# A four-layer graph network: the dense layers' products with the weights, norm, residual and stores done body by body amid the sums of the following body

## The edit

A class `Folded` does a body's transposes, copies, products with the weights and outputs in two parts (4 and 3 tiles) through a single bank. TensorE runs the four pieces of body i - 1 after the slots 1 to 4 of body i (counted from 0), those of the last body after the sums. VectorE and ScalarE do the output behind the body's aggregate. In layer 1 the norm, the scaling, the split for layer 2 and the reciprocal root of the degree follow per body, and TensorE no longer waits for the last body's rows between the layers. In the first convolution the scaled rows and their column maximum are made per body, in the second the body's rows of `X` are stored by the queue that loads the slots. The loops over bodies of these three stages are unrolled, and the additions to a spare semaphore that stood behind waits on registers are gone there. Buffers that now live longer (`U`, `UD`, the maxima) are allocated by the caller, and the low-fp16 rows of layer 2 share the memory of `y1`. The diff, cut to its core:

```diff
+class Folded:
+    PARTS = ((0, 4), (4, RING))
+    def __init__(self, k, bank, src, w, ready, eng, finish):
+        self.k, self.bank, self.src, self.w, self.ready, self.eng, self.finish = k, bank, src, w, ready, eng, finish
+    def piece(self, b, r):
+        if r in (1, 3):
+            self.transposes(b, r // 2)
+        if r in (2, 4):
+            self.products(b, r // 2 - 1)
+    def transposes(self, b, h):
+        k, pe, n = self.k, self.k.pe, 2 * b + h
+        j0, j1 = self.PARTS[h]
+        pe.wait_ge(self.ready.sem, self.ready.at(b + 1))
+        if n:
+            pe.wait_ge(k.lin_out.sem, k.lin_out.at(n))
+        for j in range(j0, j1):
+            t = pe.transpose(self.bank[0:D, (j - j0) * P:(j - j0 + 1) * P], self.src[:, RING * b + j, :], k.ident[:])
+        t.then_inc(k.lin_tr.sem, 1)
+    def copy(self, b, h):
+        k, a, n = self.k, self.k.a, 2 * b + h
+        j0, j1 = self.PARTS[h]
+        a.wait_ge(k.lin_tr.sem, k.lin_tr.at(n + 1))
+        if n >= 2:
+            a.wait_ge(k.lin_mm.sem, k.lin_mm.at(n - 1))
+        a.activation(k.aT[h][0:D, 0:(j1 - j0) * P], self.bank[0:D, 0:(j1 - j0) * P], ACT.Copy).then_inc(k.lin_copied.sem, 1)
+    def products(self, b, h):
+        k, pe, n = self.k, self.k.pe, 2 * b + h
+        j0, j1 = self.PARTS[h]
+        pe.wait_ge(k.lin_copied.sem, k.lin_copied.at(n + 1))
+        for j in range(j1 - j0):
+            t = pe.matmul(self.bank[:, j * D:(j + 1) * D], k.aT[h][0:D + 1, j * P:(j + 1) * P], self.w[0:D + 1, 0:D],
+                          start=True, stop=True)
+        t.then_inc(k.lin_mm.sem, 1)
+    def output(self, b, h):
+        k, n = self.k, 2 * b + h
+        j0, j1 = self.PARTS[h]
+        self.eng.wait_ge(k.lin_mm.sem, k.lin_mm.at(n + 1))
+        self.finish(slice(RING * b + j0, RING * b + j1),
+                    self.bank[:, 0:(j1 - j0) * D].rearrange("p (t d) -> p t d", d=D)).then_inc(k.lin_out.sem, 1)
+    def last(self):
+        for r in range(1, 5):
+            self.piece(BODIES - 1, r)
...
+            if i:
+                folded.piece(i - 1, r)
+    def sync(self, ended=None):
         k, sp = self.k, self.k.sp
         sp.wait_ge(k.done.sem, k.done.at(0))
-        with sp.Fori(0, BODIES // 2) as p:
-            self.loads(p, 0)
-            self.loads(p, 1)
-        self.loads(BODIES // 2, 0)
-    def tensor(self, u_last):
-        with self.k.pe.Fori(0, BODIES // 2) as p:
-            self.products(p, 0, u_last)
-            self.products(p, 1, u_last)
-        self.products(BODIES // 2, 0, u_last)
+        for i in range(BODIES):
+            self.loads(i // 2, i % 2)
+            if ended and i >= 2:
+                ended(i - 2)
+        if ended:
+            ended(BODIES - 2)
+            ended(BODIES - 1)
+    def tensor(self, u_last, folded):
+        for i in range(BODIES):
+            self.products(i, u_last, folded)
+        folded.last()
...
+        folded = Folded(k, bank, k.T, k.wl[0], k.agg, v,
+                        lambda t, out: v.tensor_tensor(k.X[:, t, :], out, k.X[:, t, :], ALU.add))
...
                 v.tensor_tensor(k.T[:, tiles, :], num, k.H[:, tiles, :], ALU.add).then_inc(k.agg.sem, 1)
+                v.wait_ge(k.deg_sqrt.sem, k.deg_sqrt.at(i + 1))
+                v.reciprocal(k.rc[:, tiles], k.rc[:, tiles]).then_inc(k.deg_rec.sem, 1)
+                folded.output(i, 0)
+                folded.output(i, 1)
+                v.wait_ge(k.lin_out.sem, k.lin_out.at(2 * i + 2))
+                norm.center(i)
+                norm.variance(i)
+                norm.scale(i)
+                v.wait_ge(k.deg_rec.sem, k.deg_rec.at(i + 1))
+                begin(k, i)
+                v.wait_ge(k.hi.sem, k.hi.at(i + 1))
+                v.tensor_tensor(k.T[:, tiles, :], k.T[:, tiles, :], Ua[:, tiles, 0:D], ALU.subtract).then_inc(k.res.sem, 1)
...
+        def scalar_sums():
+            for i in range(BODIES):
                 for j in range(RING):
                     a.wait_ge(k.free.sem, k.free.at(RING * i + j + 1 - RING))
                     a.wait_ge(k.done.sem, k.done.at(RING * i + j + 1))
                     a.activation(lo[:, j, :, :], halves(ps[j])[:, :, 1, :], ACT.Copy, scale=1.0 / LO).then_inc(k.low.sem, 1)
+                tiles = tiles_of(i)
+                a.wait_ge(k.deg0.sem, k.deg0.at(i + 1))
+                a.sqrt(k.rc[:, tiles], k.rc[:, tiles]).then_inc(k.deg_sqrt.sem, 1)
+                folded.copy(i, 0)
+                folded.copy(i, 1)
+                norm.square(i)
+                norm.deviation(i)
+                a.wait_ge(k.begun.sem, k.begun.at(i + 1))
+                a.activation(Ua[:, tiles, 0:D], k.T[:, tiles, :], ACT.Copy).then_inc(k.hi.sem, 1)
+                a.wait_ge(k.res.sem, k.res.at(i + 1))
+                a.activation(Ua[:, tiles, D:2 * D], k.T[:, tiles, :], ACT.Copy, scale=LO).then_inc(k.u_ready.sem, RING)
...
-        vector(), scalar(), tensor(), blocks.sync()
-        for x in (v, a, pe, k.pool):
-            x.wait_ge(k.agg.sem, k.agg.at(BODIES))
+            blocks.tensor(k.lo2, folded)
+        scalar(), vector(), scalar_sums(), tensor(), blocks.sync()
+        for x in (v, a, k.pool):
+            x.wait_ge(k.u_ready.sem, k.u_ready.at(TILES))
         norm.end()
+        folded.end()
...
-        degree_columns(k, UNIT)
-        with ExitStack() as first:
-            lin = Linear(k, first, "l1", k.T, w, D, True, add_to_x(k))
...
-            for e in (v, a, pe):
-                e.wait_ge(k.u_ready.sem, k.u_ready.at(TILES))
-                e.wait_ge(k.part.sem, k.part.at(0))
+        degree_columns(k, UNIT, rc_is_there=True)
...
             v.tensor_tensor(k.T[:, tiles, :], z[:], over(scale[:, tiles], D), ALU.mult).then_inc(k.agg.sem, 1)
+            vector_end(i)
...
                 a.activation(lo[:, j, :], ps[j][:, D:2 * D], ACT.Copy, scale=1.0 / LO).then_inc(k.low.sem, 1)
+            scalar_end(i)
...
     for e in (v, a, k.pe, k.pool):
-        e.wait_ge(k.agg.sem, k.agg.at(BODIES))
+        e.wait_ge(k.lin_out.sem, k.lin_out.at(2 * BODIES))
...
+        folded = Folded(k, bank, k.T, k.wl[1], k.agg, a, lambda t, out: a.activation(k.H[:, t, :], out, ACT.Relu))
+        def vector_end(b):
+            t = tiles_of(b)
+            v.wait_ge(k.lin_out.sem, k.lin_out.at(2 * b + 2))
+            v.tensor_tensor(UD2[:, t, :], k.H[:, t, :], over(k.dinv[:, t], D), ALU.mult).then_inc(k.scaled.sem, 1)
+            v.wait_ge(k.scaled.sem, k.scaled.at(b + 1))
+            v.tensor_reduce(high[:, b, :], UD2[:, t, :].rearrange("p k d -> p d k"), AX.X, ALU.max).then_inc(k.high_s.sem, 1)
+        def scalar_end(b):
+            for h in range(2):
+                folded.copy(b, h)
+                folded.output(b, h)
+        gcn_sums(k, Blocks(k, ps, U, 2 * D), ps, lo, z, UD, k.dinv_out, None, folded, vector_end, scalar_end)
...
-            v.tensor_tensor(UD[:], k.H[:], over(k.dinv[:], D), ALU.mult).then_inc(k.high_s.sem, 1)
-            v.wait_ge(k.high_s.sem, k.high_s.at(1))
-            v.tensor_reduce(high[:], UD[:].rearrange("p k d -> p d k"), AX.X, ALU.max).then_inc(k.high_s.sem, 1)
+            v.wait_ge(k.high_s.sem, k.high_s.at(0))
+            v.tensor_reduce(high[:], highs[:].rearrange("p b d -> p d b"), AX.X, ALU.max).then_inc(k.high_s.sem, 1)
...
+        folded = Folded(k, bank, k.T, k.wl[2], k.agg, v, lambda t, sums: v.scalar_tensor_tensor(
+            k.X[:, t, :], sums, 0.0, k.X[:, t, :], ALU.max, ALU.add))
+        def vector_end(b):
+            folded.output(b, 0)
+            folded.output(b, 1)
+        def scalar_end(b):
+            folded.copy(b, 0)
+            folded.copy(b, 1)
+        def store(b):
+            n = RING - 1 if b == BODIES - 1 else RING
+            sp.wait_ge(k.lin_out.sem, k.lin_out.at(2 * b + 2))
+            sp.dma_start(out[RING * b * P:(RING * b + n) * P, :].rearrange("(k p) f -> p k f", p=P),
+                         k.X[:, RING * b:RING * b + n, :]).then_inc(k.x_out.sem, 16)
+            if n < RING:
+                sp.dma_start(out[NODES - LAST:NODES, :], k.X[0:LAST, TILES - 1, :]).then_inc(k.x_out.sem, 16)
+        gcn_sums(k, Blocks(k, ps, U, 2 * D), ps, lo, z, UD, k.dinv, unit, folded, vector_end, scalar_end, store)
+        sp.wait_ge(k.x_out.sem, k.x_out.at(16 * (BODIES + 1)))
...
-        linear(k, "l3a", k.T, k.wl[1], D, True, k.a, relu_to_h(k))
...
-        linear(k, "l3b", k.T, k.wl[2], D, True, k.v, relu_add_to_x(k))
-    store_x(k, out)
```

More of the change, by code:

```diff
@@ L363, in linear, with end @@
         lin.end()
+class Folded:
[40 more added lines that the diff above has]
+            self.piece(BODIES - 1, r)
+    def end(self):
+        k = self.k
+        for s in (k.lin_tr, k.lin_copied, k.lin_mm, k.lin_out):
+            s.base += 2 * BODIES
 def project(k):
@@ L1056, in loads, with products @@
                 sp.wait_ge(k.used.sem, k.used.at((RING - 1) * i + r + 1 - (RING - 1)))
-            k.settle(sp)
```

(130 more changed lines are left out.)

## The computation

```python
# layer 0: attention over the edges (untouched by the change)
# layer 1: softmax over each node's edges, per feature, then a product with W
m = relu(feat[src]) + EPS
a = exp(m - seg_max[dst]) / segment_sum(exp(m - seg_max[dst]), dst)
x = x + ((feat + segment_sum(a * m, dst)) @ W + b)
# layer 2: ten steps of propagation
out = spmm(out) * 0.9 + h * 0.1        # ten times
# layer 3: two graph convolutions, norm = dinv[src] * dinv[dst], with self loops
h = relu(segment_sum((h @ W1)[src] * norm, dst) + b1)
h = relu(segment_sum((h @ W2)[src] * norm, dst) + b2)
x = x + h
```

## The kernel as it stood

| | before |
|---|---|
| device time, median of 3 | 4558.91 us (4553.09 to 4560.44) |
| profiled execution | 4558.92 us |
| span of its trace | 4557.5 us |
| PE, PEld, DVE, ACT busy | 4125.7, 3881.8, 2141.3, 1441.4 us |
| sums of layer 1, end to end | 1551.5 to 1953.1 us |
| ten steps of layer 2 | 2036.3 to 4019 us |
| first sums of layer 3 | 4068.2 to 4259.1 us |
| second sums of layer 3 | 4307.7 to 4516.4 us |

### Profiler output for the unedited kernel

The page is one execution under the profiler, slowest core; times in us unless marked ns, Lnnn a source line. Parts: engine busy times, 40 slices in busy tenths (PEclk is TensorE's granted clock), DMA queues, the critical chain, the costliest instruction groups (busy, mean ns, idle before and its releaser), DMA issues.

```text
span 4557.5 us, 126870 instructions
## 1 busy us (share of the span) xinstructions
PE 4125.7 (91%) x46463; PEld 3881.8 (85%) x46463; DVE 2141.3 (47%) x5097; ACT 1441.4 (32%) x4516; POOL 363.5 (8%) x258
## 2 busy tenths in 40 slices
PE   2355999999999799959999999999999999979798
PEld 2355999999999555549999999999999999979798
DVE  7898999999999711162222222222222222251212
ACT  1202666666666600022222222222222222220200
POOL 1000333333333100000000000000000000000000
PEclk9556999999999899969999999999999999989898
DMA  1001444444444433215555555555555555547374
GB/s 35 1 1 33 155 150 152 145 144 144 144 148 153 140 113 113 81 65 202 203 204 205 202 201 202 204 203 203 201 202 202 204 204 202 201 154 217 123 217 118
DMA packets 303924, 705.16 MB, mean 155 GB/s; under 512 B 32475, under 2 KB 228443, under 8 KB 303832
## 3 DMA queue, kind: packets, MB, share of 16 engines
q1 hardware_dynamic: 303832, 703.89, 47.1%
HBM read 620.51 MB, written 83.32 MB: 154 GB/s over the span
## 4 chain that ended last, share of the span: by engine, by line
PE 63%; issue 19%; DVE 8%; POOL 6%; ACT 2%; SPq 1%; DMA 1%; POOLq 0%; DVEq 0%; ACTq 0%
PE sum L1343 44%; PE sum L1076 13%; POOL wv L839 6%; PE sum3a L1076 4%; DVE onerank L603 1%; DVE prodb L591 1%; DVE bt L566 1%; DVE junk L187 1%; DVE sameb L571 0%; SPq L204 0%; PE l_mm L317 0%; DVE q_highb L385 0%; DVE prod L593 0%; PE qkv_mm L317 0%; DVE col L220 0%
## 5 line engine op out<-in xcount | busy, mean ns | idle before, releaser
L1343 PE MATMUL sum<-u2a,ring 128*128 128x192 f16 x12005 | 993.0, 246 | 12.6 <-ACT u2a L1299 12.6
L1343 PEld LDWEIGHTS sum<-u2a,ring 128*128 128x128 fp8e4 x12005 | 992.0, 98 | 13.0 <-issue 12.8
L1343 PE MATMUL sum<-u2b,ring 128*128 128x192 f16 x12005 | 991.2, 246 | 0.0
L1343 PEld LDWEIGHTS sum<-u2b,ring 128*128 128x128 fp8e4 x12005 | 990.5, 98 | 0.0
L1351 DVE TENSOR_TENSOR z<-lo,sum 128x96 f32<-128x96 f32 x490 | 124.7, 254 | 1123.6 <-ACT lo L1366 1123.6
L1076 PE MATMUL sum<-u,ring 128*128 128x385 f16 (+1 forms) x4802 | 609.7, 288 | 30.9 <-ACT u L1177 22.6
L1076 PEld LDWEIGHTS sum<-u,ring 128*128 128x128 fp8e4 x4802 | 435.0, 98 | 205.7 <-issue 45.2
L858 PE MATMUL pk<-kv,hT 128*128 128x192 f16 x4900 | 487.8, 247 | 31.6 <-ACT kvs L942 16.2
L858 PEld LDWEIGHTS pk<-kv,hT 128*128 128x128 f16 x4900 | 408.6, 99 | 45.9 <-ACT kvs L942 31.7
L839 POOL TENSOR_TENSOR wv<-kvs,wv 128x480 f32<-128x480 f32 x245 | 351.3, 1434 | 1023.8 <-ACT wv L928 1023.8
L942 ACT ACTIVATE kvs<-pk 128x384 f32<-128x384 f32 x735 | 303.7, 437 | 274.1 <-POOL wv L839 196.4
(11 more groups left out here) (235 smaller groups left out, 3703.9 us busy)
## 6 DMA issues: line engine op xcount, KB each, us to landing
ring<-adjacency_t SPq DMA_DIRECT2D x490, 800.0 KB, 4.3
ring<-adjacency SPq DMA_DIRECT2D x147, 896.0 KB, 4.9
rows<-slot_rows_d SPq DMA_DIRECT2D x245, 320.0 KB, 6.3
adjacency<-row SPq DMA_DIRECT2D x49, 800.0 KB, 3.4
adjacency_t<-col SPq DMA_DIRECT2D x49, 800.0 KB, 6.0
out_dram<-X SPq DMA_DIRECT2D x1, 2304.0 KB
slot_rows_d<-slot_rows SPq DMA_DIRECT2D x4, 156.2 KB
es<-in_src_dram SPq DMA_DIRECT2D x25, 18.0 KB, 1.7
```

The costliest lines, as they stand in the source:

```text
L1343: m = pe.matmul(ps[r][:, 0:2 * D], w[:, t // 2, :, t % 2], U[:, t, 0:2 * D], start=t == 0, stop=t == TILES - 1)
```

## Timing with the edit

Change in run time: -1.6%.

| | before | after |
|---|---|---|
| device time, median | 4559.67 us (4 runs, 4553.09 to 4560.7) | 4484.64 us (4 runs, 4483.85 to 4488.57) |
| ratio, 95% interval | | 0.984 (0.9823 to 0.9857) |
| span of the trace | 4557.5 us | 4483.2 us |

The change makes the kernel 75 us, 1.6%, faster. The profiled execution of after took 4484.9 us. Where the time went is read from the chain of waits: each stage runs from its first sum to the step behind its last sum, each seam from there to the next first sum.

The account below looks back on a forecast made before the run. The three seams, 170.5 us, were taken as exposed on the path, with TensorE the limit amid the sums. A gain of 107 us less 53 us (42 + 11) for pieces nets 54 us: 4505 us, range 4485 to 4526 us.

Parts of the forecast that it names:

- Where the time was: At the three seams behind the sums: 83, 47 and 40.5 us, 170.5 us together, all on the path, TensorE mostly not busy.
- What stays exposed: At the seams only the last body's share stays, about 26, 21 and 16 us, a gain of about 107 us.
- TensorE's own time for the pieces: Amid the sums, transposes and products cost 0.77 + 1.54 us per body at full clock, 42 us in 18 bodies.
- entering and leaving the four pieces: Amid the sums, switching into and out of a body's pieces adds 0.6 us per body, 11 us.
- Waits in the pieces: Should not arise; if each of 72 pieces made TensorE wait 1.5 us, 108 us more, about 4602 us.

## Afterwards

### Why the prediction was nearly right, and what it overpriced

The main cause is shown: the kernel became 75 us faster because the work behind each body's sums (transposes, products with the weights, outputs, norm, split, stores) of six bodies in seven runs in the shadow of the next body's sums. With the same instructions held back behind the sums of their stage the kernel took 4622.65 us, against 4484.64 us with them in place and some 4560 us before. By the traces the seams gave back 108.7 us (3.9 us of it through an early start of layer 2) and the pieces cost 41.6 us amid the sums, 67.1 us net; another 6.7 us came from the unrolled loops.

- **Where the time was** was right. The forecast put the limits at the three seams behind the sums, 170.5 us together in its windows (their edges lie up to 1 us from those of the chain of waits), all on the path. They shrank from 172.9 us by the chain to 68.1 us. That TensorE is mostly not busy there holds for the first seam only (33.6 of 83 us); in the second it was busy for 22.7 of 47 us and in the third for 22.75 of 40.5 us. The sum didn't use this.
- **What stays exposed** was right to within two us or so. It was forecast as 26 us for the first seam with 2 us hidden by an early start of layer 2, 21 us for the second and 16 us for the third. Measured were 28.7 us with 3.9 us won back in layer 2, so 24.8 us; 22.0 us; and 17.4 us. The gain was forecast at 107 us and is 108.7 us. The single terms, most of them estimates, were off by up to 2 us and in part cancel, which is luck: the last body's half products in layer 1 were put at 7 us and took 8.1, its norm, scaling and split at 10 us and took 8.9; the half products behind the last sums were put at 6 us and took 8.0 us.
- **TensorE's own time for the pieces** was right: 42 us forecast from the lines of a body at full clock, 2.28 us per body in layer 1 and 2.33 us in the convolutions measured, 41.6 us in 18 bodies. With the products in these pieces issued twice the kernel took 30.3 us more, about the 28 us that they lengthen; it is a real cost, paid in full, not filled idle time.
- **The step that failed is a term of the sum:** "I add 0.6 us per body for entering and leaving the four pieces, 11 us". No such cost was measured. In the trace the last sum before a piece, the piece and the next sum touch, and the sums keep their length (8.03 us per 49 in layer 1, with and without doubled products). The spacing of the bodies says the same: 59.69 us in layer 1, against 57.44 us with the loops unrolled and no pieces plus 2.28 us of pieces. The Trainium skill (TensorE: Matmul & The Clock Gate, section "Architectural detail") says that TensorE's queue can pull weight loads ahead of matmuls in flight; the touching lines agree with it (in one body of the first convolution the next sums' weight loads begin at 4090.05 us and the last product ends at 4090.32), though no run here isolates it.
- **A second term was left out:** the unrolled loops. The kernel before with its loops unrolled and nothing else took 4549.02 us, 11.3 us less. Of this, 6.7 us lies in the sums of the convolutions, whose bodies then follow every 29.23 us instead of 29.7, and it stays after the change: 29.23 + 2.33 = 31.56 us is just the spacing of the bodies after it.
- Both errors point the same way. With 41.6 - 6.7 = 34.9 us for the cost in place of 53 us, and 108.7 us of gain in place of 107, the forecast of 4505 us would have been 4485 us; measured were 4484.64 us, 0.4 us below the range.
- **Waits in the pieces**, the way to a slower kernel, did not come about. In each body of layer 1 VectorE ended its string some 7.2 us before it was needed again, and in the first convolution, the tightest of the three stages for it, 5.35 us before.

The clock is a part of the reason why the place pays. Amid the sums, at a granted clock of 1.00 (2.4 GHz), four products take 0.87 us. In the first and third seam after the change they take 2.04 us at a granted clock of 0.50 (1.2 GHz), in the first after a stretch of 11.6 us in which TensorE was busy for 0.88 us; in the second seam they take 1.26 us at 0.85, a mean of both levels. With all of the work held back they take the same 2.04 us in most bodies, at 0.50 where it was read. The clock explains a factor of 2 between the levels; seven products in a row went from 2.93 us at 0.50 to 1.54 us at 1.00 in the last seam before the change. The rest of the step from 0.87 to 2.04 us was not taken apart. The Trainium skill (TensorE: Matmul & The Clock Gate, section "Part 1: The HAM clock gate") states two levels, 1.2 and 2.4 GHz, the lower being the state of an idle array; the traces agree with it.

### What to carry to other kernels

Where a tiled stage is bound by one engine and is followed by a serial string over several engines, put the string of tile i - 1 amid the work of tile i: it then costs only the binding engine's own time at its full clock, here 2.3 us a body, in place of some 6 us a body in the seams before (108.7 us over 18 bodies) or of 8 to 16 us when the same code stands by itself. Price it as the seam that remains for one tile plus the pieces' length; add no fee for switching unless a trace shows one, and check that the other engines' string ends before the next tile needs them. Price by itself whatever else the rewrite brings, such as unrolled loops.

### What the runs showed that I had not expected

- Fp32 transposes and products can be put amid a dense stream of fp8 by fp16 matmuls without any gap: 0.44 us for four transposes, and the next 49 sums take their 8.03 us.
- The loops over bodies cost 0.4 to 0.5 us per body in the convolutions (29.23 us against 29.7 in the first) and nothing that can be seen in layer 1 (57.44 us unrolled, 57.38 before).
- One bank and two parts suffice in the shadow, though the same string standing alone is worse than the old one with six banks: 118.2 us against 83.2 in the first seam.
